# Attention between two routed FFNs: plain fp32 projections, score maxima moved within SBUF and 1.5 turns ahead

**Profile.** The page is one execution under the profiler, slowest core; times in us unless marked ns, Lnnn a source line. Parts: engine busy times, 40 slices in busy tenths (PEclk is TensorE's granted clock), DMA queues, the critical chain, the costliest instruction groups (busy, mean ns, idle before and its releaser), DMA issues.

```text
span 614.0 us, 11513 instructions
## 1 busy us (share of the span) xinstructions
PE 509.7 (83%) x3374; PEld 349.7 (57%) x3374; DVE 390.9 (64%) x852; ACT 318.4 (52%) x612; POOL 254.0 (41%) x410
## 2 busy tenths in 40 slices
PE   6139999999249999999999999998732799999960
PEld 6128888888224544454444554442332688888850
DVE  4845555555148888888888888882138555555536
ACT  3734333333111578888888888789640333333310
POOL 6884666675411112222222222111420566666730
PEclk9999999999655699999999999999955799999995
DMA  7781111111153334444544444411120111111116
GB/s 239 227 229 32 48 48 47 46 48 40 38 108 82 84 90 114 107 120 115 126 116 117 109 108 99 104 39 28 48 56 18 30 49 48 48 46 48 48 50 180
DMA packets 107953, 51.86 MB, mean 84 GB/s; under 512 B 73088, under 2 KB 94976, under 8 KB 107904
## 3 DMA queue, kind: packets, MB, share of 16 engines
q1 hardware_dynamic: 101856, 40.48, 25.9%
q0 software_dynamic: 4992, 10.23, 5.3%
q10 hardware_dynamic: 1056, 0.52, 0.3%
HBM read 30.76 MB, written 20.45 MB: 83 GB/s over the span
## 4 chain that ended last, share of the span: by engine, by line
PE 66%; DVE 13%; issue 6%; DMA 5%; POOL 5%; ACT 4%; SPq 1%; DVEq 0%; POOLq 0%; ACTq 0%
PE MISC L1136 11%; PE S L1156 11%; PE PVB L1184 9%; DVE mx L990 6%; PE ST L1127 6%; PE ST L1169 5%; PE S L1119 3%; PE ST L1121 3%; PE ST L1119 3%; PE S L1121 3%; PE S L1120 3%; PE ST L1120 3%; POOL w_exp L491 2%; ACT xn_v L642 2%; PE PVB L1114 2%
## 5 line engine op out<-in xcount | busy, mean ns | idle before, releaser
L990 DVE TENSOR_REDUCE mx<-S 128x1 f32<-128x512 f32 x256 | 171.0, 684 | 33.8 <-PE S L1156 32.1
L690 ACT ACTIVATE big<-ST 128x1024 f32<-128x1024 f32 x128 | 130.4, 1022 | 25.8 <-PE ST L1169 24.3
L1156 PE MATMUL S<-stack,qz 128*128 128x512 f32 x256 | 123.4, 489 | 7.7 <-DVE mx L990 3.0
L521 POOL DMA_INDIRECT y_tok<-big,idx x78 | 76.7, 983 | 63.0 <-ACT big L671 63.0
L1156 PEld LDWEIGHTS S<-stack,qz 128*128 128x128 f32 x256 | 51.9, 204 | 77.9 <-DVE mx L990 47.5
L929 DVE TENSOR_TENSOR big<-ST,big 128x512 f32<-128x512 f32 x78 | 53.9, 692 | 65.3 <-PE ST L1121 59.2
L515 POOL DMA_INDIRECT big<-x_tok,idx x78 | 76.0, 974 | 42.0 <-issue 23.2
L1136 PE MATMUL MISC<-w_exp,turned 128*128 x624 | 82.8, 276 | 1.4 <-ACT big L671 1.1
L1169 PE MATMUL ST<-stack,kz 128*128 128x512 f32 x256 | 82.4, 404 | 0.6 <-ACT big L690 0.2
L671 ACT ACTIVATE big<-MISC 128x128 f32<-128x128 f32 x78 | 21.7, 278 | 111.2 <-PE MISC L1136 111.2
L1136 PEld LDWEIGHTS MISC<-w_exp,turned 128*128 128x128 f32 x624 | 75.8, 192 | 2.2 <-issue 2.2
(11 more groups left out here) (158 smaller groups left out, 727.4 us busy)
## 6 DMA issues: line engine op xcount, KB each, us to landing
stack<-qk_hop SPq DMA_DIRECT2D x16, 512.0 KB, 4.1
qk_hop<-qk_hl SPq DMA_DIRECT2D x96, 64.0 KB, 2.0
big<-in_w_gate_up SPq DMA_DIRECT2D x8, 512.0 KB, 6.6
att_hop<-o_sb SPq DMA_DIRECT2D x16, 256.0 KB, 4.3
qz<-qk_hop SPq DMA_DIRECT2D x64, 48.0 KB
x_tok<-xn_v SPq DMA_DIRECT2D x8, 256.0 KB, 2.3
w_exp<-in_w_down SPq DMA_DIRECT2D x8, 256.0 KB, 5.9
yg<-y_tok SPq DMA_DIRECT2D x16, 128.0 KB, 2.2
```

What stands on the lines that cost most here:

```text
L521: pool.indirect_dma_start(y_tok, bass.IndirectOffsetOnAxis(ap=idx[:, j, 1:2], axis=0), y_out[:, j % 2, :], None).then_inc(q.stored[j % 2], 16)
L690: act.activation(prob[:, cp, b, :, :].rearrange("p c s -> p (c s)"), ST[k % 2][:, :], ACT.Exp, scale=HD ** -0.5).then_inc(a_exp, 1)
L990: dve.tensor_reduce(mx[:, c % 2, u:u + 1], SB[u % 2][:, :], X, ALU.max).then_inc(a_max, 1)
L1156: pe.matmul(SB[u % 2][:, :], qz[:, b, P * ch:P * (ch + 1)], k_st(r), start=True, stop=True).then_inc(a_s, 1)
```

**Timings so far.**

| what | value |
|---|---|
| time, median of 3 runs | 615.82 us (615.11 to 617.07) |
| profiled execution: its time, its span | 615.72 us, 614.0 us |
| busy share of the span: TensorE, VectorE, ScalarE, GpSimd | 83%, 64%, 52%, 41% |
| busy in 280 to 320 us (steady turns): TensorE, VectorE, ScalarE | 39.62, 34.65, 33.46 of 40 us |
| busy in 414 to 440 us (last turns): TensorE, VectorE, ScalarE | 22.53, 5.97, 22.52 of 26 us |
| granted TensorE clock in 280 to 320 us | 1.00 |
| output evictions (one a tile): first, thirteenth, last start | 228.5, 407.83, 441.0 us |
| max_hop write, issue to landing (median) | 1.5 us |
| two qz fills, issue time on SyncE's queue | 0.73 us |

**Computes.**

```python
# x: (4, 512, 128) fp32; 16 heads of 8; 8 experts of 512, top 2
x = x + 0.5 * ffn(layernorm(x), ...)        # routed FFN
x = x + attn(layernorm(x), Wqkv, bqkv, Wo, bo)
x = x + 0.5 * ffn(layernorm(x), ...)        # the same FFN

def attn(x, Wqkv, bqkv, Wo, bo):
    B, S, D = x.shape; H = 16; hd = D // H
    qkv = (x @ Wqkv.T + bqkv).reshape(B, H, S, 3 * hd)   # no transpose: a "head" is a block of 32 tokens
    q, k, v = split(qkv, 3, axis=-1)
    scores = einsum('bhsd,bhtd->bhst', q, k) / sqrt(hd)
    vals = einsum('bhst,bhtd->bhsd', softmax(scores), v)
    return vals.reshape(B, S, D) @ Wo.T + bo
```

**Patch.** q, k and the output are projected with plain fp32 matmuls from the fp32 operands, without split parts. The row of maxima goes from SBUF to SBUF in four transfers instead of through DRAM in five. The score maxima run eight units (half a turn) less ahead of the scores: units 8 to 15 of tile c+1, then units 0 to 7 of tile c+2. The x transpose and the q, k and v projections move from tile c+4 to c+3 within a turn, the transpose of the maxima from the start of a turn to its step 5. The value products are issued in two groups of two calls. The output bias is added to x early by GpSimd, and VectorE adds the projected output to it. SyncE's queue is put in another order, and all 22 turns are written out instead of looped.

```diff
@@ -237,20 +230,24 @@
...
+
+        AHEAD = 8
+
+        def score_units(c, k):
+
+            return [(c + 1 + (AHEAD + j) // 16, (AHEAD + j) % 16) for j in (2 * k, 2 * k + 1)]
 
         class Steps:
 
@@ -363,27 +360,19 @@
                 sp.dma_start(qz[32 * b:32 * b + KROWS, b, :].bitcast(f32), qk_hop[c % 2, 0, 32 * b:32 * b + KROWS, :])\
                     .then_inc(a_qz[b], 16)
 
-            def max_write(it, c):
-
-
-                if it is not None or c > 0:
-                    sp.wait_ge(a_mrow[(c - 1) % 4], quarter_no(it, c - 1) * 64 + 64)
-                sp.wait_ge(a_negm, tile_no(it, c) + 1)
-                sp.dma_start(max_hop, neg_m[:, :].bitcast(f32)).then_inc(a_mhop, 16)
-
-            def max_read(it, c):
+            def max_move(it, c):
 
                 n, r = tile_no(it, c), c % 4
-                sp.wait_ge(a_mhop, n * 16 + 16)
+                sp.wait_ge(a_negm, n + 1)
                 for b in range(NB):
                     row = 32 * b + KROWS
-                    sp.dma_start(q_st(r)[row:row + 1, :].bitcast(f32),
-                                 max_hop[NC * b:NC * (b + 1), :].rearrange("(o a) s -> o (a s)", o=1))\
-                        .then_inc(a_mrow[r], 16)
+                    sp.dma_start(q_st(r)[row:row + 1, :].bitcast(f32).rearrange("o (a s) -> o a s", a=NC),
+                                 neg_m[NC * b:NC * (b + 1), :].bitcast(f32)).then_inc(a_mrow[r], 16)
 
             def out_write(it, c):
 
                 sp.wait_ge(a_o, tile_no(it, c) + 1)
+                wait(sp, a_nd, tile_no(it, c) * 32)
                 sp.dma_start(att_hop, o_sb[:, :]).then_inc(a_ohop, 16)
 
             def out_read(it, c):
@@ -399,38 +388,31 @@
             def turn(it, c):
                 ok = lambda n: it is not None or 0 <= n < TILES
                 if ok(c + 2):
-                    fill_qz(it, c + 2, 3)
+                    fill_qz(it, c + 2, 1)
                 if ok(c + 5):
                     results(it, c + 5)
-                if ok(c + 3):
-                    qk_write(it, c + 3)
-                if ok(c + 1):
-                    max_write(it, c + 1)
-                if ok(c + 1):
-                    max_read(it, c + 1)
-                if ok(c + 3):
-                    qk_read(it, c + 3)
+                if ok(c + 2):
+                    fill_qz(it, c + 2, 2)
                 if ok(c - 1):
                     out_write(it, c - 1)
                 if ok(c + 3):
-                    fill_qz(it, c + 3, 0)
-                    fill_qz(it, c + 3, 1)
+                    qk_write(it, c + 3)
+                if ok(c + 2):
+                    fill_qz(it, c + 2, 3)
                 if ok(c - 1):
                     out_read(it, c - 1)
+                if ok(c + 1):
+                    max_move(it, c + 1)
                 if ok(c + 3):
-                    fill_qz(it, c + 3, 2)
+                    qk_read(it, c + 3)
+                    fill_qz(it, c + 3, 0)
 
             results(None, 0)
-            for_turns(sp, turn)
-
-        def for_turns(eng, turn):
-
-            for c in range(-4, 3):
-                turn(None, c)
-            with eng.Fori(0, TILES // 4 - 2) as it:
-                for c in range(3, 7):
-                    turn(it, c)
-            for c in range(TILES - 5, TILES + 2):
+            for_turns(turn)
+
+        def for_turns(turn):
+
+            for c in range(-4, TILES + 2):
                 turn(None, c)
 
 
...
@@ -558,31 +542,15 @@
                 n = tile_no(it, c)
                 pool.wait_ge(a_rec, n + 1)
 
-                wait(pool, a_vl, n)
+                wait(pool, a_op, n)
                 pool.tensor_tensor(out=vals[:, :], in0=nd[:, 0, :], in1=nd[:, 1, :], op=ALU.mult).then_inc(a_vals, 1)
 
-            def vals_lo(it, c):
-
-                n = tile_no(it, c)
-                pool.wait_ge(a_vh, n + 1)
-                pool.tensor_tensor(out=vh[:, 1, :], in0=vals[:, :], in1=vh[:, 0, :].bitcast(f32), op=ALU.subtract)\
-                    .then_inc(a_vl, 1)
-
-            def xa_lo(it, c):
-
-                n = tile_no(it, c)
-                pool.wait_ge(a_xah, n + 1)
-                pool.tensor_tensor(out=xa[:, 1, :], in0=xa_f[:, :], in1=xa[:, 0, :].bitcast(f32), op=ALU.subtract)\
-                    .then_inc(a_xal, 1)
-
             def residual(it, c):
 
                 n = tile_no(it, c)
-                pool.wait_ge(a_oA, n + 1)
+                pool.wait_ge(a_xn, n + 1)
                 xt = x_sb[:, ds(n, 1), :].rearrange("p a d -> p (a d)")
-                pool.tensor_tensor(out=oA[:, :], in0=oA[:, :], in1=bo_sb[:, :], op=ALU.add).then_inc(a_ob, 1)
-                pool.wait_ge(a_ob, n + 1)
-                pool.tensor_tensor(out=xt, in0=xt, in1=oA[:, :], op=ALU.add).then_inc(a_x, 1)
+                pool.tensor_tensor(out=xt, in0=xt, in1=bo_sb[:, :], op=ALU.add).then_inc(a_xb, 1)
 
             def turn(it, c):
                 ok = lambda n: it is not None or 0 <= n < TILES
@@ -590,14 +558,11 @@
                     rstd_pool(pool, st, 1, 0, GROUPS - 1)
                 if ok(c - 2):
                     normalise(it, c - 2)
-                    vals_lo(it, c - 2)
                 if ok(c + 4):
                     rest(it, c + 4)
-                if ok(c - 2):
-                    residual(it, c - 2)
-                if ok(c + 4):
-                    xa_lo(it, c + 4)
-            for_turns(pool, turn)
+                if ok(c + 3):
+                    residual(it, c + 3)
+            for_turns(turn)
 
 
...
@@ -704,7 +667,8 @@
                 n = tile_no(it, c)
                 act.wait_ge(a_mT, n + 1)
 
-                wait(act, a_mhop, n * 16)
+                if it is not None or c > 0:
+                    act.wait_ge(a_mrow[(c - 1) % 4], quarter_no(it, c - 1) * 64 + 64)
                 act.activation(neg_m[:, :], MISC[0:NB * NC, 0:P], ACT.Copy, scale=-1.0).then_inc(a_negm, 1)
 
             def xa_evac(it, c):
@@ -713,8 +677,7 @@
                 act.wait_ge(a_xT, n + 1)
 
                 wait(act, a_vp, n)
-                act.activation(xa_f[:, :], MISC[:, 0:P], ACT.Copy)
-                act.activation(xa[:, 0, :], MISC[:, 0:P], ACT.Copy).then_inc(a_xah, 1)
+                act.activation(xa_f[:, :], MISC[:, 0:P], ACT.Copy).then_inc(a_xa, 1)
 
             def qk_evac(it, c):
 
@@ -735,22 +698,6 @@
                 wait(act, a_ohop, n * 16)
                 act.activation(o_sb[:, :], PVB[:, :], ACT.Copy).then_inc(a_o, 1)
 
-            def vals_hi(it, c):
-
-                n = tile_no(it, c)
-                act.wait_ge(a_vals, n + 1)
-
-                wait(act, a_op, n)
-                act.activation(vh[:, 0, :], vals[:, :], ACT.Copy).then_inc(a_vh, 1)
-
-            def op_evac(it, c):
-
-                n = tile_no(it, c)
-                act.wait_ge(a_op, n + 1)
-
-                wait(act, a_oA, n)
-                act.activation(oB[:, :], PVB[:, P:2 * P], ACT.Copy).then_inc(a_oB, 1)
-
             def turn(it, c):
                 ok = lambda n: it is not None or 0 <= n < TILES
                 if it is None and c == TILES + 1:
@@ -759,25 +706,21 @@
                     act.wait_ge(a_pv, 2 * TILES)
                     normalise_act(act, 1, 0, GROUPS - 1)
                 for k in range(8):
-                    if k == 1 and ok(c + 1):
+                    if k == 1 and ok(c + 3):
+                        xa_evac(it, c + 3)
+                    if k == 3 and ok(c + 3):
+                        qk_evac(it, c + 3)
+                    if k == 5 and ok(c + 1):
                         negm(it, c + 1)
-                    if k == 6 and ok(c + 4):
-                        xa_evac(it, c + 4)
-                    if k == 7 and ok(c + 4):
-                        qk_evac(it, c + 4)
                     if ok(c):
                         exps(it, c, k)
                     if k < 2 and ok(c):
                         fill_kz(it, c, k + 2)
                     if 4 <= k < 6 and ok(c + 1):
                         fill_kz(it, c + 1, k - 4)
-                    if k == 1 and ok(c - 2):
-                        vals_hi(it, c - 2)
                     if k == 2 and ok(c - 1):
                         o_evac(it, c - 1)
-                    if k == 3 and ok(c - 2):
-                        op_evac(it, c - 2)
-            for_turns(act, turn)
+            for_turns(turn)
 
 
...
@@ -957,6 +894,8 @@
 
                 n = tile_no(it, c)
                 dve.wait_ge(a_rstd, n + 1)
+
+                wait(dve, a_xT, n - 1)
                 dve.tensor_scalar(out=xn_t[:, c % 2, :], in0=x_sb[:, ds(n, 1), :].rearrange("p a d -> p (a d)"),
                                   scalar1=mv[:, TILES, 0:1], scalar2=rs[:, TILES, 3:4], op0=ALU.subtract, op1=ALU.mult)\
                     .then_inc(a_xn, 1)
@@ -998,10 +937,10 @@
             def project(it, c):
 
                 n = tile_no(it, c)
-                dve.wait_ge(a_oB, n + 1)
-
-                wait(dve, a_x, n)
```

(114 more changed lines are left out.)

**After the run.** The kernel now needs 1.9% more time.

The changed kernel takes 628.26 us (624.74 to 631.22, 4 runs) against 615.89 us (615.11 to 617.07): ratio 1.0187, interval 1.0164 to 1.0211. It is slower by 12.4 us; a gain of 7.8 us was forecast.

What follows compares the result with a forecast made beforehand. TensorE was taken to bound the steady turns, busy 39.6 of 40 us. Gains of 4 + 2 us at the ends and about 2 us from the turns took 615.89 us to 608 us, range 598 to 618.

Steps and rivals of the forecast that it cites:

- 4 + 2 us at the ends of attention: Start and end of attention: about 4 us from maxima running half a turn less ahead, about 2 us from the last tile's steps.
- its own 15.0 us: SyncE's queue: the maxima's row arrives near 15.0 us into a turn, while the next turn's scores want it at 14.3.
- the 2 us that the forecast booked from the turns: Steady turns: only about 2 us kept of TensorE's 9 us, with the turn staying near 14.9 us.
- The case named as the strongest on the slower side: Maxima's row lands at 16 us, each of 14 turns stalls 1 us more, end at 622 us; chance of slower 0.17.
- The sum: Whole kernel: 4 + 2 us at the ends and about 2 us from the turns, near 608 us.
- The TensorE term: Projections in each turn: six matmul records for eight, about 0.6 us less TensorE time, turn 14.3 us if nothing else binds.

**Why the prediction was wrong.**

The forecast was 608 us, a gain: about 4 + 2 us at the ends of attention, and from the turns 2 us of the 0.6 us of TensorE time that each would save, since a late row of maxima would about hold the turn at its old length. The result is 628.26 us against 615.89 (ratio 1.0187, interval 1.0164 to 1.0211). Two parts of the change cost more than the others give: the moves of the maxima behind the q/k writes on SyncE's queue, and the value products in double calls (two calls of eight matmul records each, one right behind the other). With both undone the same kernel took 604.69 us (ratio 0.9798, interval 0.9774 to 0.9823).

**Main cause: the place of the maxima's moves on SyncE's queue.** The prediction saw this wait and mis-sized it. It let the writes start 7.2 us into a turn and the row land at 15.0 us. In the trace the low parts of q and k are ready, and the writes start, 7.9 us after a turn's first scores (VectorE makes them behind eight row maxima and other work; it was 7.9 us with the value calls single again, too). Writes and fill take 3.9 us where 3.6 were assumed, the output reads 0.9 where 1.8 were, the first three moves 1.9 us where 0.84 was, and the landing 1.6 us: 16.4 us with the gaps. The next turn's first scores wait for that, so the turn becomes the length of this loop, 16.2 us in half of the turns against 14.94; in two of the longer ones the output reads took 1.7 and 2.0 us. By its own 15.0 us the loop was already longer than the old turn, so the 2 us that the forecast booked from the turns did not follow from it. With the q/k writes put behind the moves and nothing else changed, the wait was gone and the kernel took 619.45 us (ratio to the kernel before 1.0052, interval 1.0033 to 1.0070). With the transpose of the maxima one step sooner it took 630.18 us: the row was waiting for the queue, not the queue for the row. The case named as the strongest on the slower side, a row landing at 16 us, was the right one, with its chance set too low.

**Second cause, missed altogether: the double value calls.** The sum put the grouping at nothing, without a reason. In the kernel before, TensorE and VectorE already alternate through two PSUM buffers S: VectorE needs about 13 us of a turn of 14.9, and TensorE must bring it a new S in time. Sixteen value records in a row take 1.85 us, VectorE drains both buffers and idles up to 2 us, twice a turn; later in the turn TensorE waits for VectorE. The kernel before with the double calls alone took 637.14 us (ratio 1.0325, interval 1.0295 to 1.0356). In the changed kernel this loss lies behind the other: undone alone it left 626.84 us, within the noise of 628.26; undone together with the queue's order, 604.69 us against 619.45 with the order alone. The two do not add: the commonest turn is 16.18 us with both in place, 16.17 with only the queue's order, 15.70 with only the double calls and 14.72 with neither.

**The TensorE term was mis-sized.** The 0.6 us a turn came from the durations of single matmuls, 275 ns. Those overlap: the six old q/k products start 0.11 us apart. From the first of them to the score product behind them it is 0.66 us, and for the two new ones (four records) 0.37 us, as TensorE's timeline shows, before and then after:

```profile
309.49 0.26 PE L1213 MATMUL MISC<-xa,w_qk 128*128 128x128 f32 x1
...
310.15 0.67 PE L1169 MATMUL ST<-stack,kz 128*128 128x512 f32 x2
```

```profile
303.26 0.61 PE L1149 MATMUL MISC<-xa_f,w_small 128*128 128x128 f32 x4
303.63 0.47 PE L1095 MATMUL S<-stack,qz 128*128 128x512 f32 x1
```

For the output projection it is 0.31 and 0.21 us. So about 0.40 us were there to be had. TensorE was busy for 39.6 of 40 us before, and yet with both losses undone the commonest turn fell by 0.22 us only, from 14.94 to 14.72: TensorE then waited 2.4 us for VectorE's maxima and 1.6 us for the stack between 240 and 380 us, where it had waited for next to nothing. The Trainium skill's Perfetto Trace Analysis, section Identifying the Most-Contended Engine, says that matmul busy share is not a good measure of how close a kernel is to the peak, because pipelined instructions look smaller in the trace. No run here measures the distance to the peak; that the matmuls are pipelined the trace bears out, with 0.275 us for each and 0.11 us from one start to the next.

**The ends were right in sign and put too small.** 6 us were forecast. In the changed kernel the first output eviction comes 5.5 us sooner (223.01 against 228.54), and from the last one to the end it is 169.0 us instead of 173.1, but the last three turns take 38.5 us instead of 33.1. With both losses undone the stretch to the first eviction and the one from the thirteenth on give 6.9 and 2.3 us, 9.2 of the 10 us by which that span is shorter; the twelve turns, four of them longer than 14.72 us, give 0.8. No run separates the half turn less of lead from the shorter output path or the other parts of the start.

What the move within SBUF is worth at its place: with the maxima through DRAM there the kernel took 646.12 us. About 0.5 us a turn of that is the longer hop (4.1 against 3.6 us from the queue to the first scores). Much of the rest came with a lower granted clock, below 0.75 in seven stretches between 210 and 420 us against one; no run separates it from slower issues on the queue. What the plain fp32 products, the half turn less of lead and the written-out loop each give was not tried alone.

**What to carry to other kernels.**

When a value that the next stage needs moves closer to its use, follow the queue that carries it: list what stands ahead of it, with issue times, and close the loop from one turn to the next; the row was ready 3.2 us before the queue came to it. Where two engines hand buffers to each other and each is busy for most of a turn, ask how long the full buffers feed the one while the other does something else: here two maxima of 0.68 us against a block of 1.85 us, and grouping the matmuls cost 20 us in the kernel before. Undo suspects together as well as one by one: undoing the second cause gave 1.4 us with the first one in place, which is within the noise, and about 15 us without it.

**What the runs showed of the hardware.**

- An issue on SyncE's queue is not priced by its bytes: one 2 KB move from four SBUF partitions into a row of one took 0.57 us of the queue (median of 64), the read of the same 2 KB from DRAM in the kernel before 0.25 us, a 512 KB read of the stack 0.39 us. The Trainium skill's Perfetto Trace Analysis, section What "DMA-bound" means, says that this window on the issuing engine's track is the making of descriptors and not the movement of data; the trace fits that, with 1.6 us from the start of the last move's issue to its landing.
- A lower clock can follow a long wait of TensorE. In the changed kernel one turn took 18.5 us: the output reads held the queue for 2.0 us instead of 0.9, TensorE was busy for 1.83 of 4 us, and in the next 4 us the granted clock was 0.58. Windows of that stretch:

```profile
328.00:332.00 4.00, 1.83 (x10) 1.05 (x7) 2.94 (x5) 1.03 (x1) 0.45 (x1) 1.00 0.14 24
332.00:336.00 4.00, 4.00 (x15) 1.91 (x19) 2.50 (x5) 3.26 (x5) 0.00 (x0) 0.58 0.59 198
336.00:340.00 4.00, 3.91 (x26) 2.23 (x19) 2.33 (x6) 2.05 (x5) 0.60 (x2) 0.99 0.00 0
```

That was the only such stretch of the changed kernel between 220 and 420 us, though TensorE waited in every turn. And a wait as long came without it: with the value calls single and the old order on the queue, TensorE was busy for 2.03 of 4 us and kept the full clock:

```profile
332.00:336.00 4.00, 2.03 (x12) 0.79 (x13) 1.64 (x2) 1.24 (x2) 0.45 (x1) 1.00 0.48 143
336.00:340.00 4.00, 4.00 (x23) 2.37 (x23) 3.28 (x8) 3.35 (x6) 0.00 (x0) 1.00 0.19 59
```

So a wait can cost a stretch partly at 1.2 GHz on top, which no sum of waits shows; which wait does is not settled here.
